# Moving P times V next to the scores in the steady steps of a fused attention and MLP block

**Trace summary.** How to read it: one execution, slowest core, us unless ns; L and a number is a source line. 1 busy time by engine, 2 the same in 40 slices (tenths; PEclk the granted TensorE clock), 3 DMA queues, 4 the chain that set the end, 5 groups by cost and what they waited for, 6 DMA issues and landing times.

```text
span 263.4 us, 7071 instructions
## 1 busy us (share of the span) xinstructions
PE 254.9 (97%) x2980; PEld 215.8 (82%) x2980; DVE 185.9 (71%) x294; ACT 154.6 (59%) x314; POOL 99.1 (38%) x96
## 2 busy tenths in 40 slices
PE   7999899999997999999999999999999999999995
PEld 7979778787876879897878889997878889988895
DVE  5866985699887867546989786546988776266653
ACT  5656565567586673654588774554676743155540
POOL 1397096409635634023067425024165421130000
PEclk9999999999999999999999999999999999999999
DMA  6943200000200000003000001000000000100002
GB/s 238 358 155 102 85 5 5 0 2 0 82 2 1 2 0 19 25 22 100 2 2 0 2 0 42 0 22 21 2 4 0 2 0 22 60 0 2 0 0 80
DMA packets 6798, 9.69 MB, mean 37 GB/s; under 512 B 1008, under 2 KB 5360, under 8 KB 6768
## 3 DMA queue, kind: packets, MB, share of 16 engines
q1 hardware_dynamic: 6480, 8.70, 9.9%
q10 hardware_dynamic: 288, 0.56, 0.6%
HBM read 7.15 MB, written 2.10 MB: 35 GB/s over the span
## 4 chain that ended last, share of the span: by engine, by line
PE 86%; DVE 5%; ACT 3%; issue 3%; POOL 1%; DVEq 0%; POOLq 0%; ACTq 0%
PE ps_m L316 29%; PE ps_m L619 13%; PE ps_a L316 9%; PE ps_c L316 5%; PE ps_c L566 4%; PE ps_a L529 3%; PE ps_a L511 3%; PE ps_c L543 3%; PE ps_a L619 2%; PE ps_c L619 2%; PE ps_c L324 2%; PE ps_c L552 2%; PE ps_a L431 1%; PE ps_a L373 1%; DVE sum_inv L1374 1%
## 5 line engine op out<-in xcount | busy, mean ns | idle before, releaser
L316 PE MATMUL ps_m<-h_hi,w_hi 128*128 128x512 f32 x116 | 49.8, 429 | 1.5 <-ACT gate L918 1.5
L316 PE MATMUL ps_m<-h_lo,w_hi 128*128 128x512 f32 x116 | 45.5, 393 | 0.0
L316 PE MATMUL ps_m<-h_hi,w_lo 128*128 128x512 f32 x116 | 45.5, 393 | 0.0
L924 ACT ACTIVATE g_hi<-gate 128x512 fp32r<-128x512 f32 x32 | 20.3, 635 | 36.6 <-DVE gate L1416 36.6
L1052 POOL TENSOR_TENSOR s_sb<-s_sb,s_max 128x1024 f32<-128x1024 f32 x12 | 23.5, 1958 | 28.8 <-DVE s_max L1367 28.8
L1408 DVE SCALAR_TENSOR_TENSOR gate<-ps_m,vec,gate 128x512 f32<-128x512 f32 x28 | 20.9, 747 | 13.2 <-PE ps_m L316 10.3
L1074 POOL TENSOR_TENSOR g_lo<-gate,g_hi 128x512 fp32r<-128x512 f32 x12 | 15.9, 1323 | 33.8 <-ACT g_hi L924 33.8
L316 PEld LDWEIGHTS ps_m<-h_hi,w_hi 128*128 128x128 f32 x116 | 21.8, 188 | 7.6 <-ACT gate L918 2.3
L619 PE MATMUL ps_m<-w_hi,g_hi 128*128 128x256 f32 x96 | 27.8, 289 | 0.0
L619 PE MATMUL ps_m<-w_lo,g_hi 128*128 128x256 f32 x96 | 27.0, 281 | 0.0
L619 PE MATMUL ps_m<-w_hi,g_lo 128*128 128x256 f32 x96 | 27.0, 281 | 0.0
(11 more groups left out here) (188 smaller groups left out, 618.5 us busy)
## 6 DMA issues: line engine op xcount, KB each, us to landing
out<-y SPq DMA_DIRECT2D x16, 128.0 KB, 1.7
x_in<-x SPq DMA_DIRECT2D x3, 512.0 KB, 3.4
gate<-weights SPq DMA_DIRECT2D x2, 512.0 KB, 6.0
y<-weights SPq DMA_DIRECT2D x2, 512.0 KB, 5.1
w_raw<-weights SPq DMA_DIRECT2D x2, 512.0 KB, 3.8
w_raw<-weights SPq DMA_DIRECT2D x3, 256.0 KB, 5.5
x<-x SPq DMA_DIRECT2D x1, 512.0 KB, 4.1
s_sb<-mod_w ACTq DMA_DIRECT2D x1, 512.0 KB, 4.9
```

The lines of the kernel that those rows point to most:

```text
L316: last = pe.matmul(dst, lhs[a][:, k, lhs_at], rhs[b][:, k, rhs_at], start=(k == 0 and (a, b) == PARTS[0]), stop=(k == n - 1 and (a, b) == ...
L924: act.activation(g_hi[:, j, :], gate[:, j % 2, :], ACT.Copy).then_inc(g_hi_done, 1)
```

**Starting point.**

| quantity | value |
|---|---|
| time, median of 3 runs (265.32 to 270.93) | 266.09 us |
| profiled execution, its time and its span | 265.23 us, 263.4 us |
| TensorE busy | 254.9 us (97%) |
| VectorE busy | 185.9 us (71%) |
| ScalarE busy | 154.6 us (59%) |
| GpSimd busy | 99.1 us (38%) |
| steady stretch 121 to 158 us: TensorE, VectorE | 37.00, 30.54 us |
| VectorE gate_up, gated, g_second, each | 0.75, 0.72, 0.72 us |
| VectorE reciprocal of the sums | 1.76 us |

**Computes.**

```python
x = x + _attention(_adaln(x, c, ...), mask, qkv_w, proj_w, proj_b)
x = x + _mlp(_adaln(x, c, ...), w1, b1, w2, b2)
# _adaln:     h = x / max(rms(x), EPS) * norm_w;  h * scale + shift
# _attention: attn = where(mask == 0, -inf, q k^T / 4); a row that is all -inf becomes 0;
#             softmax(attn) v, then @ proj_w.T + proj_b
# _mlp:       x1, x2 = split(x @ w1.T + b1);  silu(x1) * x2 @ w2.T + b2
```

**Patch.** On TensorE, steps of stage_x at t = 0 to 2 now run P times V after the up product of chunk b, directly ahead of the scores of tile t + 2; the projection of tile t runs in step t + 1, ahead of the gate product of chunk b, and that of tile 3 ends the stage. VectorE's masking of tile t + 1 and the normalisation of tile t - 1 move to the start of a step, and g_second of chunk a goes to VectorE in every group and that of chunk b to GpSimd, so the two swap in the group with the lead. ScalarE's and GpSimd's lists follow. The last MLP orders its last two down chunks by output tile.

```diff
--- before.py
+++ after.py
@@ -622,17 +622,23 @@
 
             def last_mlp(m):
 
-                for step in range(FJ + DOWN_LAG):
+                for step in range(FJ + DOWN_LAG - 2):
                     if step < FJ:
                         mlp_gate(m, step, (ps_a, ps_m)[step % 2], 1)
                         mlp_up(m, step, (ps_a, ps_m)[step % 2], 1)
                     j = step - DOWN_LAG
-                    if j >= 0:
+                    if 0 <= j < FJ - 2:
                         wait_g(m, j)
                         for t in range(TILES):
-                            last = down_chunk(m, t, j, last_banks[t])
-                            if j == FJ - 1:
-                                last.then_inc(down_done, 1)
+                            down_chunk(m, t, j, last_banks[t])
+                wait_g(m, FJ - 2)
+                down_chunk(m, 0, FJ - 2, last_banks[0])
+                down_chunk(m, 1, FJ - 2, last_banks[1])
+                wait_g(m, FJ - 1)
+                for t in range(TILES):
+                    if t >= 2:
+                        down_chunk(m, t, FJ - 2, last_banks[t])
+                    down_chunk(m, t, FJ - 1, last_banks[t]).then_inc(down_done, 1)
 
             def early(more):
 
@@ -650,11 +656,17 @@
                     else:
                         p_transposed(g, t)
                         mlp_up(m, a)
+                    if t > 0:
+                        projection(g, t - 1)
                     if b < FJ:
                         mlp_gate(m, b)
-                    p_times_v(g, t)
-                    if b < FJ:
+                    if t < TILES - 1:
                         mlp_up(m, b)
+                        p_times_v(g, t)
+                    else:
+                        p_times_v(g, t)
+                        if b < FJ:
+                            mlp_up(m, b)
                     if t + 2 < TILES:
                         scores(g, t + 2)
                     if t == 2:
@@ -666,7 +678,7 @@
                             wait_w_lo(pe, W_CHUNKS - 2)
                             wait_w_lo(pe, W_CHUNKS - 1)
                         mlp_down(m, 0, range(early(more)))
-                    projection(g, t)
+                projection(g, TILES - 1)
 
             def first_group():
 
@@ -929,22 +941,20 @@
                     a, b = 2 * t + lead, 2 * t + 1 + lead
                     gate_parts(m, a)
                     p_copies(g, t)
-                    if t == 3:
-                        x1_norm(g, 1)
-                    if t > 0:
-                        x1_squares(g, t - 1)
+                    if t > 1:
+                        x1_norm(g, t - 2)
                     if more and t == 3:
                         x_norms(g + 1)
-                    if t + 1 < TILES:
+                    if t < TILES - 1:
+                        gate_parts(m, b)
                         g_first(m, a)
-                        gate_parts(m, b)
                         exps(g, t + 1)
                     else:
                         if b < FJ:
                             gate_parts(m, b)
                         g_first(m, a)
-                    if t == 1 or t == 3:
-                        x1_norm(g, t - 1)
+                    if t > 0:
+                        x1_squares(g, t - 1)
                     if more and t == 1:
                         x_squares(g + 1)
                     if b < FJ:
@@ -985,6 +995,7 @@
             def stage_y(g, more):
                 if more:
                     h1_parts(g + 1)
+                x1_norm(g, TILES - 2)
                 x1_squares(g, TILES - 1)
                 x1_norm(g, TILES - 1)
                 if more:
@@ -1088,15 +1099,18 @@
                     .then_inc(w_lo_done, 1)
 
             def stage_x(g, m, more):
+                lead = g == 1
                 for t in range(TILES):
+                    b = 2 * t + 1 + lead
                     y_bias(m, t)
+                    if t + 1 < TILES:
+                        subtract_max(g, t + 1)
                     if t > 0:
                         x1_power(g, t - 1)
-                    if t + 1 < TILES:
-                        subtract_max(g, t + 1)
                     if more and t == 1:
                         x_power(g + 1)
-                    g_second(m, 2 * t + 1)
+                    if b < FJ:
+                        g_second(m, b)
 
             def v_cleared(t):
 
@@ -1432,27 +1446,28 @@
                 lead = g == 1
                 for t in range(TILES):
                     a, b = 2 * t + lead, 2 * t + 1 + lead
+                    if lead and t == 0:
+                        g_second(m, 0)
+                    if 0 < t < TILES - 1:
+                        scores_masked(g, t + 1)
                     if t > 0:
-                        x1_add(g, t - 1)
-                    if lead:
-                        g_second(m, 2 * t)
+                        normalise_o(g, t - 1)
                     if 0 < t < TILES - 1:
                         scores_max(g, t + 1)
                     if more and t == 2:
                         x_clamp(g + 1)
                     gate_up(m, a)
+                    if t > 0:
+                        x1_add(g, t - 1)
                     gated(m, a)
-                    normalise_o(g, t)
+                    if t == TILES - 1:
+                        normalise_o(g, t)
+                    if b < FJ:
+                        gate_up(m, b)
+                        gated(m, b)
+                    g_second(m, a)
                     if t > 0:
                         x1_clamp(g, t - 1)
-                    if b < FJ:
-                        gate_up(m, b)
-                    if t + 2 < TILES:
-                        scores_masked(g, t + 2)
-                    if b < FJ:
-                        gated(m, b)
-                    if not lead:
-                        g_second(m, 2 * t)
 
             def first_group():
                 first_scores_max(0)
```

**Effect.** The kernel now needs 0.69% more time.

The changed kernel is slower by 0.7%: over 21 runs of each the ratio to the kernel before is 1.0069, 95% interval 1.0048 to 1.0089, about 1.8 us. The medians of all runs are 267.97 us after and 266.90 us before. Some executions of each kernel run 1% to 3% longer, the profiled one of the changed kernel among them (it lost about 4 us at its start, where the granted TensorE clock fell to tenths 6 and 5 in two slices), and every ratio here compares only the others, so neither the medians nor the two spans (269.3 and 263.4 us) may be subtracted.

A forecast was written before the change was run, and what follows sets the result against it. TensorE, busy 97% of the span, was taken to bound the kernel where the change acts. 266.1 - 1.4 - 1.0 - 0.2 + 2.4 = 265.9 us, taken as 265.6 us, range 262.8 to 268.2.

The forecast's parts named there:

- its four terms: Minus 1.4 us for the wait, minus 1.0 for neighbours, minus 0.2 for the last MLP, plus 2.4 for a new wait.
- VectorE's new list: VectorE reaches the masking after gate_up, gated, g_second and a clamp, about 2.5 us behind the last product, ending near 3.8.
- The new wait ahead of the transposes: Transposes ready near 3.5 us, masking ends near 3.8: 0.4 us at t = 1 and 2 of three groups, plus 2.4.
- The projection then finds o_t just made: After the new wait at the transposes, the projection was to find its operand o_t just made; no time put on it.
- The gain of 1.0 us from neighbours: P times V beside the scores: 0.2 us (break saved, t = 0) and 0.1 (projection, t = 1, 2), three groups.
- The wait of the first steady group for the low part of an odd chunk: TensorE's 1.5 us wait for GpSimd's second part was to go with VectorE making it: minus 1.4 us.
- The last MLP: Output tiles there finish further apart, which thins the queue of stores: minus 0.2 us.
- The strongest way to the other side: VectorE falls a whole operation behind, 0.8 us lost in each of nine steps: 273 us; slower by over 2% 0.04.

**Why the prediction was wrong.**

The forecast was 265.6 us, a gain of 0.5 us; its four terms alone came to a gain of 0.2 us, and 0.3 more was taken off because two of the three times before were low. Measured was a loss of 1.8 us (ratio 1.0069, interval 1.0048 to 1.0089).

- **The main cause, and the step that failed: VectorE's new list was priced by the durations of its operations, and the clamp in it as if its operand were there.** The forecast let VectorE reach the masking after gate_up, gated, g_second "and a clamp", 2.5 us behind the last product, at both steps alike. The clamp (VectorE's 0.15 us operation on the scale of x1's norm) stands directly ahead of the masking of the scores, which the transposes need, and in step 3 directly ahead of the reciprocal of the sums, which the projection needs. It waits for a power from GpSimd, which waits for squares on ScalarE, which the change had put behind the exponentials. The changed trace has VectorE idle 0.51 us for it, and TensorE standing 0.91, 0.91 and 0.89 us at the transposes of the third tile in the three groups. With nothing changed but that clamp put behind the reciprocal and product of the next step, the kernel took 264.93 us, ratio 0.9935, and the three attention stages were 1.11, 1.12 and 1.12 us shorter: 3.35 us for that wait alone.
- **The new wait ahead of the transposes was forecast, at 0.4 us in two steps of three groups (2.4 us).** Its mechanism is right: 0.18 to 0.19 us stood where no clamp was ahead and 0.89 to 0.91 us where one was, 3.3 us in all. The part that the durations alone make is 0.17 to 0.19 us per step (1.0 us in the kernel with the late clamp), less than half of the 0.4 put on it; the clamp's wait is the rest. The parts were off as well. Counted from the start of P times V in the second group, the masking starts at 2.13 us without the clamp and 2.84 with it (forecast 2.5) and ends at 3.41 and 4.12 (forecast 3.8). TensorE's three pieces add up to 3.24 us as given, not 3.5, and measured 3.32. One value stood for two different cases.
- **"The projection then finds o_t just made" held in steps 1 and 2 and failed in step 3.** (o_t is the normalised P times V.) There the same clamp delayed the reciprocal, and in the second group the projection came 2.54 us after the transposes' start (152.11 to 154.65), against 2.25 with the clamp moved (145.92 to 148.17).
- **The gain of 1.0 us from neighbours, P times V beside the scores, did not come.** The saving was put at 0.2 and 0.1 us a group, which over three groups is 0.9. The projection, which used to share a break in the product stream with the scores or the transposes, now makes one of its own. In a kernel with only the exchange of g_second (who makes the low part of which chunk) the second and third steady groups took 35.05 and 35.63 us; with the whole change and the clamp out of the way 35.38 and 35.93, and the difference, 0.33 and 0.30 us, is the two remaining gaps of 0.17 to 0.18 us. So outside the gaps nothing was saved there; that saved and spent breaks cancel fits this but is not shown, as no run changes one of them alone. The first group took 32.17 and 32.06 us: 0.11 us less in spite of 0.34 us of gaps and a 0.4 us wait for o_t that is new. There the transposes of the next group's norm and the product behind them, 1.31 us apart (94.34 to 95.65) behind a 0.20 us wait for ScalarE with the exchange alone, are 0.84 us apart (93.01 to 93.85) without a wait in the new order. The forecast had no term for that, so the first group does not show the gain from neighbours either.
- **The wait of the first steady group for the low part of an odd chunk, forecast at 1.4 us, was right in kind and a little small.** With the exchange of g_second alone on the kernel before, VectorE making the odd chunks' low parts there, that group went from 33.98 to 32.17 us, 1.8 us, and the kernel took 264.46 us, ratio 0.9942. In the changed kernel only 0.81 us of it is left, for the waits above are paid in this group too.
- **The last MLP, forecast at 0.2 us, gives 0.35 to 0.43.** From the last projection to the end it takes 47.10 to 47.12 us in four profiles with the new order and 47.45 and 47.53 in the two with the old. The gain lies behind VectorE's last addition, where the forecast put it (the last stores): from the end of that addition to the end of the program it takes 2.12 us in the new order (in the changed kernel and with the late clamp) and 2.47 and 2.55 in the old.
- **The strongest way to the other side, VectorE an operation behind in each of nine steps, was too large.** VectorE did not fall behind by an operation; it stood still in two places a group, for an operand, and the measured time stayed far below its 273 us.

The sum from the runs: the exchange -1.8 us, the last MLP -0.35, the clamp's wait +3.35, and +0.5 for the rest of the new order (the stages with the late clamp against those with the exchange alone: -0.11, +0.33, +0.30). That is +1.7 us, against the 1.8 measured. One tiny instruction in an in-order list took back more than the rest gave.

**What to carry to other kernels.**

Price an in-order list not by the durations in it but by when each entry's operands arrive: a 0.15 us clamp on VectorE whose operand comes by way of ScalarE and GpSimd, put ahead of what the bottleneck engine waits for, cost 1.1 us per group here. Put such entries behind the operations with a deadline, as late as their own reader allows; that move alone turned the ratio of 1.0069 into 0.9935. And when a bundle of reorderings is to be judged, time its smallest part by itself: the exchange of g_second between VectorE and GpSimd in one group gave a ratio of 0.9942 by itself, and with the large move and the late clamp added it was 0.9935, the same within the intervals.

**What the runs showed of the hardware.**

Work moved from VectorE to GpSimd did not free VectorE. gated, a VectorE operation whose two large operands and whose result all lie in SBUF, takes 0.69 us alone. With the late clamp and the second part (g_lo, the low part of a hidden chunk) of chunk a moved to GpSimd, it took 1.54 us beside that g_lo (126.47 to 127.75 us). In the changed kernel it took 1.63 us beside GpSimd's subtraction of the maxima (136.60 to 138.51 us), while the addition to x that began beside the same operation, one of whose operands lies in PSUM, kept the 0.42 us that it has elsewhere:

```profile
137.10 0.42 DVE L1400 TENSOR_TENSOR x<-ps_c,x_res 128x256 f32<-128x256 f32 x1
137.43 1.63 DVE L1430 SCALAR_TENSOR_TENSOR gate<-w_raw,gate 128x512 f32<-128x512 f32 x1
```

Both times gated ends about 0.55 us after GpSimd does (139.06 against 138.51; 128.29 against 127.75), and so it does in all six such pairs in the steady groups of the changed kernel and all fifteen with the move, within 0.02 us. The mean of all 32 went from 715 ns before to 878 ns in the changed kernel and to 1118 ns with the extra g_lo on GpSimd, and the ratio to the kernel before was 0.9987 where the same kernel without the move had 0.9935. It goes the other way too: in the kernel before, GpSimd's g_lo at 81.70 us began 0.14 us behind VectorE's own g_lo (81.56, 0.69 us) and took 1.70 us, where the other eleven of that kernel took 1.27 to 1.30. So some 0.4 us of the 1.70 us that the forecast laid to GpSimd came with VectorE's operation beside it.

The Trainium skill, page "SBUF — State Buffer", section "SBUF: two separate sides", says that VectorE and GpSimd contend for a shared pair of ports, an exclusive lock held for the whole instruction by whichever starts first, also by a VectorE operation with two SBUF inputs against a GpSimd operation that reads SBUF. The traces agree: the one that starts second is the one that takes longer, and VectorE's operation ends nearly as if it had begun only when GpSimd's was over (0.55 us after it, where it takes 0.69 alone).
